# Relative positions of both pairs of a quad in one fill of two PSUM banks

## The edit

The `rel` fills of the two pairs are listed next to each other for the same lines, at every second step (every fourth in the first quad), and the matmuls of both are issued together at the second of the two. They alternate between the row groups of the two pairs, and their results go to both banks. The semaphore rises by two at the end.

```diff
--- before.py
+++ after.py
@@ -297,7 +297,7 @@
         for g in range(DUOS):
             put(START, "q", 0, slab, g)
     for k in range(2 * len(LINES)):
-        put(START, "rel", 0, k // len(LINES), k % len(LINES))
+        put(START, "rel", 0, k % 2, k // 2)
     for jj in range(CHUNK):
         put(2 * jj + 2, "v", 0, jj, 0)
     for s in range(UNITS):
@@ -305,10 +305,10 @@
             put(s, "nm", 0, s // BATCH - 1, 0)
     put(UNITS, "nm", 0, BATCHES - 1, 0)
     for k in range(2 * len(LINES)):
-        put(2 * k + 1, "rel", 0, 2 + k // len(LINES), k % len(LINES))
+        put(4 * (k // 2) + 1, "rel", 0, 2 + k % 2, k // 2)
     for quad in range(2, ALL_QUADS):
         for k in range(2 * len(LINES)):
-            put(PER_QUAD * (quad - 1) + LAG + k, "rel", quad // QUADS, 2 * (quad % QUADS) + k // len(LINES), k % len(LINES))
+            put(PER_QUAD * (quad - 1) + LAG + 2 * (k // 2), "rel", quad // QUADS, 2 * (quad % QUADS) + k % 2, k // 2)
     for c in range(1, NCH):
         first = (c - 1) * QUADS * PER_QUAD
         for k in range(2 * DUOS):
@@ -604,20 +604,23 @@
                             ins = pe.matmul(dst[0:T, t * C:(t + 1) * C], onT[:, kt, (2 * h + t) * T:(2 * h + t + 1) * T], chip.wo[:, kt],
                                             start=kt == 0, stop=kt == 1)
                 else:
-                    slab, r = divmod(a * 2 * HD, P)
+                    slab, _ = divmod(a * 2 * HD, P)
                     if b == 0:
                         emptied(pe, number["q", c, slab, DUOS - 1])
+                    if a % 2 == 0:
+                        return
                     at, count = LINES[b]
-                    by_line = [q[r:r + 2 * HD, slab].rearrange("p (i l k) -> p i l k", i=CHUNK, l=GRID) for q in (qT, qW)]
                     for g in range(count):
-                        for hh in range(2):
-                            for kind_w in range(2):
-                                o = hh * SLOT + kind_w * REL_W0
-                                rhs = by_line[kind_w][:, :, at + g, :]
-                                ins = pe.matmul(dst[o:o + 32, g * CHUNK * GRID:(g + 1) * CHUNK * GRID],
-                                                chip.rel[r:r + 2 * HD, kind_w, at + g, o:o + 32], rhs,
-                                                start=True, stop=True, skip_group_check=True)
-                ins.then_inc(s_fill, 1)
+                        for pr in range(2):
+                            r = (a - 1 + pr) * 2 * HD % P
+                            for hh in range(2):
+                                for kind_w, q in enumerate((qT, qW)):
+                                    o = hh * SLOT + kind_w * REL_W0
+                                    rhs = q[r:r + 2 * HD, slab].rearrange("p (i l k) -> p i l k", i=CHUNK, l=GRID)[:, :, at + g, :]
+                                    ins = pe.matmul(bank[o:o + 32, (n - 1 + pr) % 2, g * CHUNK * GRID:(g + 1) * CHUNK * GRID],
+                                                    chip.rel[r:r + 2 * HD, kind_w, at + g, o:o + 32], rhs,
+                                                    start=True, stop=True, skip_group_check=True)
+                ins.then_inc(s_fill, 2 if kind == "rel" else 1)
 
             def operands(u, hh):
                 quad, i, pr = place(u)
```

## What the kernel has to compute

```python
attn = jnp.einsum('bqd,bkd->bqk', q * scale, k)
r_q = q.reshape(b * nh, h, w, hd)
rel_h = jnp.einsum('bhwc,hkc->bhwk', r_q, Rh)
rel_w = jnp.einsum('bhwc,wkc->bhwk', r_q, Rw)
attn = (attn.reshape(b * nh, h, w, h, w) + rel_h[:, :, :, :, None] + rel_w[:, :, :, None, :]).reshape(b * nh, h * w, h * w)
attn = jax.nn.softmax(attn, axis=-1)
out = jnp.einsum('bqk,bkd->bqd', attn, v)
```

## Where the time went without the edit

| what | value |
|---|---|
| median of three runs | 2599.68 us |
| the profiled execution, by its own time | 2602.82 us |
| span of the profile | 2600.8 us |
| TensorE matmuls busy | 2354.4 us (91%) |
| VectorE busy | 1200.1 us (46%) |
| ScalarE busy | 968.2 us (37%) |
| mean granted TensorE clock | 0.946 |

### One profiled run, no edit

How to read it: one execution, slowest core, us unless ns; L and a number is a source line. 1 busy time by engine, 2 the same in 40 slices (tenths; PEclk the granted TensorE clock), 3 DMA queues, 4 the chain that set the end, 5 groups by cost and what they waited for, 6 DMA issues and landing times. The chain is left out here.

```text
span 2600.8 us, 58331 instructions
## 1 busy us (share of the span) xinstructions
PE 2354.4 (91%) x22227; PEld 1945.2 (75%) x22228; DVE 1200.1 (46%) x2805; ACT 968.2 (37%) x1610; POOL 488.3 (19%) x557
## 2 busy tenths in 40 slices
PE   6999999999596998999999899995999999999994
PEld 3767676899575995667766799995666767799993
DVE  4655555322553443655655522226565554722224
ACT  3354453353011443344453244440455353133331
POOL 2100000443100111000000434432010101234441
PEclk9899899999796998899999999997899999999997
DMA  5000005111002102000005121114100001511114
GB/s 144 2 8 8 9 8 163 61 39 51 29 0 87 36 14 63 2 8 9 8 9 164 51 76 39 39 35 114 25 9 8 8 9 26 172 37 39 39 39 127
DMA packets 67331, 118.11 MB, mean 45 GB/s; under 512 B 10088, under 2 KB 58430, under 8 KB 65878
## 3 DMA queue, kind: packets, MB, share of 16 engines
q1 hardware_dynamic: 52346, 84.95, 11.9%
q0 software_dynamic: 13920, 28.34, 3.5%
q10 hardware_dynamic: 896, 2.41, 0.3%
HBM read 72.16 MB, written 23.79 MB: 37 GB/s over the span
## 5 line engine op out<-in xcount | busy, mean ns | idle before, releaser
L1137 PE MATMUL pH_f<-xT_f,own_f 96*128 96x128 f32 (+3 forms) x4224 | 502.3, 275 | 2.0 <-DVE xT_f L1216 2.0
L1137 PEld LDWEIGHTS pH_f<-xT_f,own_f 96*128 96x128 f32 (+1 forms) x4224 | 487.0, 191 | 3.0 <-DVE xT_f L1216 2.9
L486 ACT ACTIVATE pt_a<-E_a 98x784 f32<-98x784 f32 x288 | 237.4, 824 | 389.6 <-PE E_a L649 389.6
L1146 PE MATMUL pY_f<-w,hT_f 128*128 (+1 forms) x2112 | 373.0, 326 | 3.0 <-DVE y_f L1227 3.0
L519 DVE TENSOR_REDUCE nm_a<-S_a 98x4 f32<-98x784 f32 x288 | 280.1, 973 | 193.7 <-PE S_a L637 188.3
L1146 PEld LDWEIGHTS pY_f<-w,hT_f 128*128 128x128 f32 (+1 forms) x2112 | 338.0, 185 | 4.2 <-issue 4.2
L1187 ACT ACTIVATE hT_f<-pH_f 128x384 f32<-128x384 f32 (+1 forms) x352 | 168.1, 478 | 459.6 <-PE pH_f L1137 459.6
L637 PE MATMUL S_a<-ka_a,qa_a 64*98 64x196 f32 x2304 | 275.5, 360 | 31.1 <-DVE qa_a L415 15.9
L637 PEld LDWEIGHTS S_a<-ka_a,qa_a 64*98 64x98 f32 x2304 | 176.4, 168 | 108.7 <-issue 66.5
L1227 DVE TENSOR_TENSOR y_f<-pY_f,b 128x192 f32<-128x192 f32 (+1 forms) x176 | 63.0, 358 | 402.1 <-PE pY_f L1146 397.6
L649 PE MATMUL E_a<-qa_a,ka_a 64*98 64x196 f32 x2304 | 245.0, 331 | 2.1 <-ACT pt_a L486 2.1
(11 more groups left out here) (188 smaller groups left out, 2890.0 us busy)
## 6 DMA issues: line engine op xcount, KB each, us to landing
w<-in_L_w_dram SPq DMA_DIRECT2D x6, 4608.0 KB
got_f<-expert_rows_out SPq DMA_DIRECT2D x40, 294.0 KB
ka_a<-onehot SPq DMA_DIRECT2D x6, 1568.0 KB
ka_a<-kT_a SPq DMA_DIRECT2D x72, 98.0 KB, 2.9
expert_rows_in<-xn SPq DMA_DIRECT2D x3, 2352.0 KB
rel<-in_L_rel_dram SPq DMA_DIRECT2D x3, 1792.0 KB
w<-in_L_w_dram SPq DMA_DIRECT2D x2, 1728.0 KB
res<-in_x_dram SPq DMA_DIRECT2D x4, 588.0 KB
```

Of the source, the lines that this page charges most:

```text
L486: act.activation(pt[:, u % 4], E[:, :, 0:DUO], ACT.Exp).then_inc(s_exp, 1)
L1137: ins = pe.matmul(pH[:, k % 2, g, j * rows:(j + 1) * rows], own[0:kk, k % 2, kt, f:f + P], xT[0:kk, k % 2, kt], start=kt == 0, stop=kt == 1)
L1146: ins = pe.matmul(pY[:, 0:C], hT[:, k % 2, j], w2[:, bass.ds(e * (KF * C) + j * C, C)], start=j == 0, stop=j == KF - 1)
```

## Timing with the edit

Change in run time: +3.8%.

The changed kernel takes 2700.49 us (median of four runs, 2697.72 to 2701.51), against 2599.65 us before: a ratio of 1.0383, 95% interval 1.0363 to 1.0403. It is slower by about 100 us: on the side that was forecast, but by twice the 48 us, and outside the range of 2612 to 2682 us.

The account below looks back on a forecast made before the run. TensorE sets the pace today; paired fills would make scores wait for VectorE's copies and row maximum. Losses of 41 + 4 us in steps and 6 us at layer starts, +51 us less a little, gave 2648 us, range 2612 to 2682.

Parts of the forecast that it names:

- the 48 us: Whole kernel: forecast loss, +51 us less a little where TensorE still binds, giving 2648 us; slower had chance 0.82.
- the queue ahead of the row maximum: Attention steps on VectorE: four copies precede the next maximum and scores wait; two steps take 6.9 us with four-line fills.
- the second bank wait for the copy of the turned maxima: Every second pair of steps with a turn: the second bank waits for that copy, 0.8 us added.
- 41 + 4 us: Three layers' 48 pairs of steps: 1.15 us lost each, but 0.3 us in the 12 with key fills.
- the matmuls: Relative-position fills on TensorE: a pair costs about one fill, giving back some 56 us of about 112 us.
- steps with other fills: Steps where key fills load TensorE further: 0.3 us lost in each of 12 pairs, 4 us in all.
- the start of each layer: Eight fills ahead of the first scores no longer overlap fill and copy: about 2 us a layer, 6 us.

## Looking back

### Why the prediction had the right side and half the size

**The main cause.** The change halves the matmuls of the relative positions (137.96 to 77.41 us of TensorE) but makes two fills hold both PSUM banks at once and gives their copies to VectorE in one block. The waits that this makes, with the lower clock that follows them, cost more than the matmuls save: TensorE stood idle for 361 us of the span instead of 246. With the joint matmuls kept for all fills but those at the start of each layer, three changes (the fills at the start one by one, the pair behind the other fills of its step, the next row maximum ahead of the second pair's copies) brought the kernel from 2700.49 us (1.0383 of the kernel before) to 2616.27 us (1.0039).

**Right: the queue ahead of the row maximum.** The forecast said that four copies in a row on VectorE delay the next maximum, that the scores wait for it, and that two steps with a four-line pair take 6.9 us. The trace shows 7.02 us between scores two steps apart, with 2.56 us of copies, a maximum of 0.98 us and 2.15 us of idle TensorE. The wait for the maxima rose from 15.2 to 62.0 us. The forecast also let the second bank wait for the copy of the turned maxima in every second pair, 0.8 us each time; the trace has 24 such waits in the 48 pairs, 17.1 us in all. The old fills with only their order changed, both pairs of a quad in one step, lost about 45 us (1.0174 of the time before), as much as the forecast had for the 48 pairs of steps, 41 + 4 us. That is luck: in the profiled run of that kernel the quads with key fills lost 16 us and the last quads with pairs 4 us, where the forecast had 4 and 14.

**Right: the matmuls.** A pair was expected to cost TensorE about one fill, for 56 us less of some 112; by the trace it was 60.6 us less of 138.0.

**Wrong: steps with other fills.** The forecast put 41 us on 36 pairs of steps, 1.15 us each, whether value and output fills lay among them or not; 4 us on 12 pairs of steps with key fills, 0.3 us each, arguing that TensorE binds there; and nothing on the 12 pairs of the first quads. The times from the first scores of a quad (16 steps, four heads) to those of the next, summed over the three attentions of the profiled runs (us):

| quad | before | after | more | forecast |
|---|---|---|---|---|
| first, with value fills | 148.2 | 159.3 | 11.1 | 0 |
| second, with key fills | 160.6 | 180.6 | 20.0 | 3.6 |
| third, with value fills | 188.5 | 216.6 | 28.1 | 13.8 |
| fourth, with the last value fills and outputs | 200.8 | 213.0 | 12.3 | 13.8 |
| fifth, with turned outputs alone | 130.7 | 145.0 | 14.3 | 13.8 |

TensorE did bind where the key fills are: in the second attention it was busy for 52.35 of 53.53 us there. But the fill behind a pair needs the first of its two banks, and it waits for that bank's copies: 15.8 us of such waits for values, 6.5 us for turned outputs and 5.9 us for keys. So TensorE bound no longer: with the change it was busy for 53.00 of 60.18 us in that quad. Eight steps with value and output fills went from 30.4 to 39.6 us, 9.2 us where four pairs at 1.15 us had been forecast. With the start of each layer already one by one, putting the pair behind the other fills took the time from 1.0308 to 1.0227 of that before, some 21 us.

**Too small: the start of each layer.** The forecast gave 2 us a layer, 6 us in all, for eight fills that no longer overlap their copies. From the first of these fills to the first scores the three attentions took 35.7 us before and 47.5 us after, 11.8 us more. With those fills one by one again it was 35.6 us, and the kernel took 2687.42 us, a ratio of 1.0308 instead of 1.0383, about 20 us less, of which that stretch shows 12. The copies of the first attention took 14.5 us from first to last, against 10.3 us one by one, and the first pair also waited for both banks at its head.

**Not counted: the clock.** Behind a wait of 2.15 us the granted clock was 0.50, the lower of TensorE's two levels (1.2 instead of 2.4 GHz), and the scores took 1.54 us, not 0.91. The mean granted clock fell from 0.946 to 0.931, and the same number of matmuls for the scores and the turned scores kept TensorE busy for 545.2 us instead of 520.5. The Trainium skill describes such a pattern in "TensorE: Matmul & The Clock Gate", under HAM oscillation, for a kernel whose groups of matmuls each wait for a DMA: the clock falls back in the wait, and every group starts slow. The trace agrees on the pattern, with waits for copies and maxima in place of a DMA: the clock was at the lower level three times in the stretch that took 39.6 us, whose mean was 0.87, and never in the same eight steps before. Most of it follows the waits: with the three changes of order and start the mean was 0.946 again, with nothing done to the clock. But in the first quads it carries time of its own. TensorE was at the lower level for 48 us of them before and for 68 us with the change. Spare matmuls among the fills ahead of the first scores brought that to 20 us and these quads to 142.9 us, 16 us less than with the change, while the three changes, which left the lower level there at 81 us, left them at 159.6 us. In all, that kernel with spare matmuls stayed at 1.0396, as those among later steps cost time too. How many of the 100 us the clock carries stays open.

**What the runs don't settle.** The parts don't simply add. Taking the maximum first alone, with the other waits left in, measured 1.0399, no gain; as the last of the three it measured 49 us (1.0227 to 1.0039). That the second bank, held longer, took the gain of it back is argued from the scores' wait for the copies (7.0 to 18.5 us) and not shown alone. How much of the time that the three changes brought back was idle time and how much the lower clock behind it, no run separates.

### What to carry to other kernels

Packing matmuls into more row and column groups shortened TensorE's part alone (137.96 to 77.41 us, with VectorE's copies at 163.1 us before and after). Before two fills are joined, ask what the double buffer hid: with both banks full at once there is none, each fill behind the pair waits for its copies, and an engine that empties both has a block of work ahead of whatever else it feeds. A stretch where TensorE is the limit is not safe from that, as the quads with key fills showed (20.0 us lost in three attentions). Keep what closes a loop (here the row maximum ahead of the next scores) in front of copies that nobody awaits yet.

### What was not expected of the hardware

- Consecutive fills of two pairs, whose matmuls use different row groups, overlap without being issued together: with the old fills merely put one behind the other in one step, their matmuls kept TensorE busy for 113.6 us instead of 138.0. So a part of the gain needs no joint fill. Whether fills in the same row groups would overlap as well, no run shows.
- The clock fell in steps whose single waits were short: eight steps with 7.0 us of idle time in seven waits, the longest 1.6 us, had a granted clock of 0.87; the same eight steps with 0.3 us idle had 1.00.
